# A two-layer decoder on eight cores: later loads of the second attention, key parts on another engine, and GELU's rounding in three steps over two engines

### Which function is being tuned?

```python
# x, ctx: (8, 512, 256); 16 heads of 16; each core has one batch element
x = x + L0_attn(layernorm(x))             # rotary, causal
x = x + L0_xattn(ctx, layernorm(x))       # keys and values from ctx
x = x + L0_ffn(layernorm(x))              # silu(gate) * up, 768 hidden
x = x + L1_attn(layernorm(x))             # ALiBi, causal
x = x + L1_xattn(layernorm(x), ctx, ctx, fside, mask)
x = x + L1_ffn(layernorm(x))
return x

def L1_ffn(x, w1, w2):                    # w1: (1024, 256), w2: (256, 1024)
    h = gelu(bitlinear(x, w1), approximate=False)
    return bitlinear(h, w2)

def bitlinear(x, w):
    return einsum('bsi,oi->bso', quant_act(x), quant_weight(w))

def quant_act(x):
    scale = 127.0 / clip(max(abs(x), axis=-1, keepdims=True), 1e-5, None)
    return clip(round(x * scale), -128.0, 127.0) / scale
```

### What was edited?

At the start, the loads on the sync queue come in another order: the value and output weights of attention 0 and behind them the constants (`mats`, key rows) go out ahead of the second half's rotary table, and the context, the query and key weights and the bias of attention 1 go out only after the transfers that stack unit 0's rows. The value weights of attention 1 go out after those of unit 1. For unit 0 the subtractions that make the key parts (`part1`, `part2`) run on VectorE, no longer on GpSimd.

In the last layer the operation `hround` (maximum, scale, clip, all on VectorE) becomes `hmax` on VectorE, `hscale` on ScalarE and `hclip` on VectorE. Each half has its own buffers for GELU's output and what follows; those of unit 11 lie where the last layer's unquantized weights were, so its GELU waits for the end of their quantization. Twelve products of a block of ones, whose result nobody reads, stand on TensorE between unit 10's hidden products and unit 11's transposition. The numbers of `HURRY`, which weigh the priorities of the operations by kind and unit, are replaced throughout, so that the order on all engines may differ; they are left out below.

```diff
--- before.py
+++ after.py
@@ -52,7 +52,8 @@
 
 E_BANKS = 2
 RING = 5
-LATE_VO = [("stack", 0, "q", 2), ("stack", 0, "k", 2)]
+PARTS_BY_DVE = (0,)
+IDLE = 12
 WARM = 15
 PROBS = 4
 KEPT, TURNED = 6, 3
@@ -208,14 +209,14 @@
              **dict.fromkeys(("scores", "exp", "weigh_v", "weigh_p", "turn_w", "take_w", "values", "save"), "weights"),
              **dict.fromkeys(("gather", "norm_o", "turn_o", "take_o", "out", "add", "residual"), "merge"),
              **dict.fromkeys(("project_v", "take_v"), "v")}
...
     TABLE, SWITCH = {"exp": "exp", "keep": "exp", "silu": "silu", "gelu": "gelu"}, 1300
 
     def __init__(self):
@@ -237,17 +238,17 @@
         op = self.op
         op(("load_x", 0), "sp", 1200, work=2500)
         op(("load_ident",), "sp", 500, after=[("load_x", 0)], work=200)
-        op(("load_qk", 0), "sp", 500, after=[("load_ident",)], work=1900)
-        op(("load_bias", 0), "sp", 500, after=[("load_qk", 0)], work=700)
-        op(("load_rope", 0), "sp", 600, after=[("load_bias", 0)], work=1500)
-        op(("load_x", 1), "sp", 500, after=[("load_rope", 0)], work=1700)
-        op(("load_rope", 1), "sp", 1200, after=[("load_x", 1)], work=1500)
-        op(("load_ctx",), "sp", 1200, after=[("load_rope", 1)], work=1600)
-        op(("load_qk", 1), "sp", 500, after=[("load_ctx",)], work=1900)
-        op(("load_bias", 1), "sp", 500, after=[("load_qk", 1)], work=300)
-        op(("load_consts",), "sp", 2000, after=[("load_bias", 1)], work=1650)
-        op(("load_vo", 0), "sp", 1050, after=[("load_consts",)], work=3500)
-        op(("load_vo", 1), "sp", 1050, after=[("load_vo", 0)] + LATE_VO, work=3500)
+        op(("load_qk", 0), "sp", 500, after=[("load_ident",)], work=3000)
+        op(("load_bias", 0), "sp", 500, after=[("load_qk", 0)], work=1300)
+        op(("load_rope", 0), "sp", 500, after=[("load_bias", 0)], work=900)
+        op(("load_x", 1), "sp", 500, after=[("load_rope", 0)], work=1000)
+        op(("load_vo", 0), "sp", 1500, after=[("load_x", 1)], work=3300)
+        op(("load_consts",), "sp", 1600, after=[("load_vo", 0)], work=3500)
+        op(("load_rope", 1), "sp", 500, after=[("load_consts",)], work=1050)
+        op(("load_ctx",), "sp", 700, after=[("load_rope", 1), ("stack", 0, "q", 2), ("stack", 0, "k", 2)], work=1800)
+        op(("load_qk", 1), "sp", 700, after=[("load_ctx",)], work=3500)
+        op(("load_bias", 1), "sp", 700, after=[("load_qk", 1)], work=800)
+        op(("load_vo", 1), "sp", 1500, after=[("load_bias", 1), ("stack", 1, "q", 2), ("stack", 1, "k", 2)], work=3300)
         for a in (2, 3):
             free = [("out", second_half(a - 2)), ("add", second_half(a - 2))]
             op(("load_qk", a), "sp", 500, free, work=3700)
@@ -304,7 +305,7 @@
                 op(("rope_sin", n, x), "dve", dve(512), [("rope_turn", n, x)])
                 op(("rope_add", n, x), "dve", dve(512), [("rope_sin", n, x)])
                 cast_from = ("rope_add", n, x)
-            sub, cost = ("dve", dve(512)) if x == "q" else ("pool", pool(512))
+            sub, cost = ("dve", dve(512)) if x == "q" or n in PARTS_BY_DVE else ("pool", pool(512))
             op(("cast1", n, x), "act", act(512), [cast_from] + ([("stack", prev, x, part) for part in range(3)] if prev is not None else []))
             op(("part1", n, x), sub, cost, [("cast1", n, x)])
             op(("cast2", n, x), "act", act(512), [("part1", n, x)])
@@ -410,15 +411,19 @@
             n = 2 * TERNARY + half
             op(("xmax", n), "dve", 1450, [("norm", n), ("scale_w",)])
             op(("xround", n), "dve", 985, [("xmax", n)] + ([("turn_q", n - 1)] if half else []))
-            op(("turn_q", n), "pe", 430, [("xround", n)], drain=("take_q", n))
+            if half:
+                op(("idle",), "pe", 2600, after=[("hidden", n - 1, t, c) for t in range(TH) for c in range(2)])
+            op(("turn_q", n), "pe", 430, [("xround", n)], after=[("idle",)] * half, drain=("take_q", n))
             op(("take_q", n), "act", act(512), [("turn_q", n)])
             for t in range(TH):
                 for c in range(2):
                     op(("hidden", n, t, c), "pe", 500, [("take_q", n), ("quant_w", 0, 2)], drain=("gelu", n, t, c))
-                    op(("gelu", n, t, c), "act", 600, [("values", *last_cell(second_half(ALIBI))), ("hidden", n, t, c)] + ([("hround", n - 1, t)] if half else []))
-                op(("hround", n, t), "dve", 3400, [("gelu", n, t, c) for c in range(2)] + ([("turn_h", n - 1, t)] if half else []))
-                op(("turn_h", n, t), "pe", 700, [("hround", n, t)], drain=("take_h", n, t))
-                op(("take_h", n, t), "act", act(1024), [("turn_h", n, t)] + ([("out2", n - 1, t)] if half else []))
+                    op(("gelu", n, t, c), "act", 600, [("quant_w", 1, 2)] * half + [("values", *last_cell(second_half(ALIBI))), ("hidden", n, t, c)])
+                op(("hmax", n, t), "dve", 1950, [("gelu", n, t, c) for c in range(2)])
+                op(("hscale", n, t), "act", act(1024), [("hmax", n, t)])
+                op(("hclip", n, t), "dve", 760, [("hscale", n, t)])
+                op(("turn_h", n, t), "pe", 700, [("hclip", n, t)], drain=("take_h", n, t))
+                op(("take_h", n, t), "act", act(1024), [("turn_h", n, t)])
                 op(("out2", n, t), "pe", 1300, [("take_h", n, t), ("quant_w", 1, 2)], drain=("add2", n, t))
                 op(("add2", n, t), "dve", dve(256), [("out2", n, t)])
                 op(("store", n, t), "sp", 600, [("add2", n, t)], late=1150)
@@ -576,7 +581,7 @@
         self.wg, self.wu = (area[:, i * F * HID0:(i + 1) * F * HID0].rearrange("p (f h) -> p f h", f=F) for i in range(2))
         self.xparts = area[:, 2 * F * HID0:].rearrange("p (a b f c) -> p a b f c", a=2, b=3, f=F)
 
-        area = sb("ffn_area", [P, 2 * F * HID1], F32)
+        area = self.ffn_area = sb("ffn_area", [P, 2 * F * HID1], F32)
         self.wd = area[:, 0:NH0 * D].rearrange("p (h o) -> p h o", h=NH0)
         self.hT = area[:, NH0 * D:NH0 * (D + HALF)].rearrange("p (h c) -> p h c", h=NH0)
         self.silu = area[:, NH0 * (D + HALF):NH0 * (D + HALF) + 4 * HALF].rearrange("p (a c) -> p a c", a=2)
@@ -585,10 +590,11 @@
         self.w1 = sb("w1", [P, F, HID1], BF16)
         self.w2 = sb("w2", [P, NH1, D], BF16)
 
-        old = self.ks[:, 0].rearrange("p h c -> p (h c)")
-        self.h = old[:, 0:4 * HID1].bitcast(F32).rearrange("p (t c) -> p t c", t=TH)
-        self.hq = old[:, 4 * HID1:6 * HID1].rearrange("p (t c) -> p t c", t=TH)
-        self.hqT = old[:, 6 * HID1:8 * HID1].rearrange("p (t h c) -> p t h c", t=TH, h=NH1)
+        old = [self.ks[:, 0].rearrange("p h c -> p (h c)"), self.ffn_area[:].bitcast(BF16)]
+        self.h = [m[:, 0:4 * HID1].bitcast(F32).rearrange("p (t c) -> p t c", t=TH) for m in old]
+        self.hq = [m[:, 4 * HID1:6 * HID1].rearrange("p (t c) -> p t c", t=TH) for m in old]
+        self.hqT = [m[:, 6 * HID1:8 * HID1].rearrange("p (t h c) -> p t h c", t=TH, h=NH1) for m in old]
+        self.magic = sb("magic", [P, 1], F32)
         self.wsum = sb("wsum", [P, 2], F32)
         self.wscale = sb("wscale", [P, 2], F32)
         self.winv = sb("winv", [P, 2], F32)
@@ -977,21 +983,25 @@
                 if self.unmet(act, "values", *last_cell(second_half(ALIBI))):
                     act.wait_ge(*self.ended("values", *last_cell(second_half(ALIBI))))
                 if half_of(n):
-                    if self.unmet(act, "hround", n - 1, t):
-                        act.wait_ge(*self.ended("hround", n - 1, t))
-                nc.scalar.activation(self.h[:, t, c * S:(c + 1) * S], self.bank_of(*op)[:], ACT.Gelu,
+                    if self.unmet(act, "quant_w", 1, 2):
+                        act.wait_ge(*self.ended("quant_w", 1, 2))
+                nc.scalar.activation(self.h[half_of(n)][:, t, c * S:(c + 1) * S], self.bank_of(*op)[:], ACT.Gelu,
                                                  scale=self.xback[:, half_of(n), t:t + 1]).then_inc(done, 1)
+            elif kind == "hscale":
+                t = op[2]
+                if self.unmet(act, "hmax", n, t):
+                    act.wait_ge(*self.ended("hmax", n, t))
+                h = self.h[half_of(n)][:, t]
+                nc.scalar.activation(h, h, ACT.Identity, bias=self.magic[:], scale=self.hst[:, TH * half_of(n) + t, 3:4]).then_inc(done, 1)
             elif kind == "take_h":
                 t = op[2]
                 if self.unmet(act, "turn_h", n, t):
                     act.wait_ge(*self.ended("turn_h", n, t))
-                if half_of(n):
-                    if self.unmet(act, "out2", n - 1, t):
-                        act.wait_ge(*self.ended("out2", n - 1, t))
-                nc.scalar.activation(self.hqT[:, t].rearrange("p h c -> p (h c)"), self.bank_of(*op)[:].bitcast(BF16), ACT.Copy).then_inc(done, 1)
+                nc.scalar.activation(self.hqT[half_of(n)][:, t].rearrange("p h c -> p (h c)"), self.bank_of(*op)[:].bitcast(BF16), ACT.Copy).then_inc(done, 1)
```

(42 more changed lines are left out.)

### What did one profiled run look like?

One profiled execution on the slowest core, in us unless ns is written; L12 is line 12 of the kernel. 1 busy time (PEld: TensorE's weight loads), 2 busy tenths in 40 slices (PEclk: granted clock), 3 DMA queues, 4 the chain that ended last, 5 costly groups with the idle time before them and its releaser, 6 DMA issues.

```text
span 348.2 us, 7593 instructions; the slowest of 8 cores (343.0 to 348.2 us)
## 1 busy us (share of the span) xinstructions
PE 315.9 (91%) x2887; PEld 220.1 (63%) x2888; DVE 271.0 (78%) x623; ACT 218.1 (63%) x486; POOL 84.8 (24%) x88
## 2 busy tenths in 40 slices
PE   7597799999999999999999899999999999997473
PEld 7475466665564455678787665665677777775232
DVE  4749976877987988225245898999899999998795
ACT  2324246677568668761640565577989999992552
POOL 1305302110020011001524200020158556753100
PEclk9969699999999999999999999999999999999989
DMA  5998513044263016004367550003000300000001
GB/s 140 247 177 221 153 49 94 3 85 98 45 177 91 3 24 193 3 2 154 79 178 218 176 131 11 3 4 93 2 2 3 92 3 2 2 1 3 0 0 62
DMA packets 30176, 26.31 MB, mean 76 GB/s; under 512 B 3714, under 2 KB 26402, under 8 KB 30114
## 3 DMA queue, kind: packets, MB, share of 16 engines
q1 hardware_dynamic: 28540, 23.72, 25.3%
q0 software_dynamic: 1600, 2.10, 3.2%
HBM read 13.87 MB, written 0.52 MB: 41 GB/s over the span
## 4 chain that ended last, share of the span: by engine, by line
PE 71%; DVE 14%; DMA 5%; issue 3%; SPq 3%; ACT 3%; POOL 1%; POOLq 0%; ACTq 0%; DVEq 0%
PE bank L1333 12%; PE acc L1403 9%; PE e L1358 9%; PE e L1372 8%; PE bank L1300 5%; PE bank L1437 5%; PE acc L1392 4%; PE bank L1422 4%; DMA weights<-in_w_attn 4%; PE bank L1446 3%; SPq L698 3%; PE bank L1316 2%; PE bank L1410 2%; PE bank L1337 2%; DVE top L1095 2%
## 5 line engine op out<-in xcount | busy, mean ns | idle before, releaser
L1095 DVE TENSOR_REDUCE top<-bank 128x1 f32<-128x512 f32 (+3 forms) x152 | 91.0, 652 | 12.6 <-PE bank L1337 7.0
L916 ACT ACTIVATE probs_area<-e 128x512 f32<-128x512 f32 (+1 forms) x160 | 81.3, 552 | 23.0 <-PE e L1358 12.5
L1333 PE MATMUL bank<-ks,qs 98*128 98x512 bf16 (+3 forms) x256 | 69.4, 347 | 3.6 <-DVE v L1070 1.6
L1358 PE MATMUL e<-qs,ks 101*128 101x256 bf16 (+1 forms) x320 | 53.0, 263 | 1.0 <-ACT probs_area L916 0.5
L829 POOL TENSOR_TENSOR probs_area<-probs_area,gT 128x512 f32<-128x512 f32 x32 | 41.0, 1280 | 43.0 <-ACT probs_area L938 42.8
L931 ACT ACTIVATE gated_area<-bank,top 128x512 f32<-128x512 f32 x64 | 44.6, 713 | 1.5 <-DVE top L1092 1.4
L1092 DVE CUSTOM_DVE_ANT_0 bank<-bank,mneg 128x512 f32<-128x512 f32 x64 | 42.9, 709 | 0.5 <-PE bank L1333 0.5
L1358 PEld LDWEIGHTS e<-qs,ks 101*128 101x128 bf16 x320 | 25.1, 98 | 23.1 <-ACT probs_area L916 9.9
L1403 PE MATMUL acc<-probs_area,v 128*32 128x256 f32 (+1 forms) x640 | 39.4, 364 | 0.0
L1372 PE MATMUL e<-ident,gated_area 128*128 128x128 f32 x256 | 35.9, 277 | 0.2 <-DVE probs_area L1119 0.2
L1333 PEld LDWEIGHTS bank<-ks,qs 98*128 98x128 bf16 x256 | 24.1, 100 | 17.8 <-issue 3.7
(11 more groups left out here) (130 smaller groups left out, 519.0 us busy)
## 6 DMA issues: line engine op xcount, KB each, us to landing
ks<-parts_k SPq DMA_DIRECT2D x42, 128.0 KB, 2.5
qs<-parts_q SPq DMA_DIRECT2D x42, 128.0 KB, 2.4
weights<-in_w_attn SPq DMA_DIRECT2D x8, 512.0 KB, 5.5
ffn_area<-in_w SPq DMA_DIRECT2D x2, 1024.0 KB, 6.5
bias_row<-in_b_attn SPq DMA_DIRECT2D x4, 256.0 KB, 5.9
gT<-in_gT SPq DMA_DIRECT2D x1, 1024.0 KB, 8.0
ks<-gT SPq DMA_DIRECT2D x6, 128.0 KB, 2.5
qs<-gT SPq DMA_DIRECT2D x6, 128.0 KB, 2.4
```

Source lines behind the costliest of these rows:

```text
L916: nc.scalar.activation(self.probs[:, u % PROBS, 2 * i:2 * i + 2, q0:], self.e[(2 * u + i) % E_BANKS][:, :, q0:], ACT.Exp, scale=ISCALE).th ...
L1095: ins = nc.vector.tensor_reduce(out, bank[:, 0:keys * len(heads)].rearrange("p (h c) -> p h c", c=keys), AX.X, ALU.max)
L1333: ins = mm(bank[:, k * keys:(k + 1) * keys], self.qs[0:K_SEARCH, half_of(n), h, qt * P:(qt + 1) * P], self.ks[0:K_SEARCH, attention_of(n) ...
L1358: ins = mm(e[:, hh, q0:], self.ks[0:K_ALL, attention_of(n) % 2, h, kt * P:(kt + 1) * P], self.qs[0:K_ALL, half_of(n), h, q0:], start=hh == ...
```

### How fast was the old version?

| quantity | value |
|---|---|
| three measured times | 354.09, 371.08, 371.58 us (median 371.08) |
| the profiled execution's own time | 350.0 us |
| its span on the slowest core (core 2) | 348.2 us |
| spans of the eight cores | 343.0 to 348.2 us |
| TensorE matmuls busy | 315.9 us, 91% |
| VectorE busy | 271.0 us, 78% |
| ScalarE busy | 218.1 us, 63% |
| GpSimd busy | 84.8 us, 24% |
| share of the chain that ended last | TensorE 71%, VectorE 14%, DMA 5% |
| granted TensorE clock, 15 to 20 us / 330 to 335 us | 0.62 / 0.66 of full speed |

### Faster or slower?

The kernel now needs 1.0% less time.

The changed kernel takes 348.37 us (median of 4 executions, 347.96 to 348.9). The ratio to the kernel before is 0.9899, 95% interval 0.9859 to 0.994: about 1% faster. In some executions of every kernel part of the cores run slower, among them two of the three behind the median of 371.08 us, so the ratio and all readings inside a kernel leave such executions and cores out, and 348 against 371 is no gain of 6%.

The account below looks back on a forecast made before the run. TensorE was taken to bound the body, with time to win only in the first 40 us and last 28 us. Opening 2 us, last layer 2 us, idle products about 0: 350.0 to 354.1 less 4 gives about 348 us, range 343 to 368.

Parts of the forecast that it names:

- The opening: From the start to unit 0's search: starting 5 us earlier, less about 3 us of displaced work, nets 2 us gained.
- displaced projections: Second attention's context projections, which filled idle opening time, move behind unit 0's rows into the dense body; about 3 us lost.
- the netting: Opening against body: 5 us of earlier start less about 3 us of displaced work, counted as 2 us gained.
- The start of the search: Unit 0's attention in the opening: its search was to begin 5 us earlier.
- The row of 16 products (6.23 us): Opening, TensorE: 6.23 us taken as context projections that must then be done in the dense body.
- Held-back loads: Opening: the chain hangs on second attention's query and key weights, landing at 17.87 us; holding them back starts unit 0 sooner.
- The last layer: Last layer's rounding: scale leaves VectorE (3.0 us), ScalarE becomes the limit at 13.2 us; 2 us gained.
- moving the scale: Last layer: four scales of 0.753 us leave VectorE and cost about 1.0 us each on ScalarE.
- The idle products: Last layer, TensorE: they protect the clock but stand off the path; gain about 0.
- The strongest way to the other side: Body: displaced projections and new order stall TensorE some 8 us more, ending near 360 us; slower by over 2% given 0.08.
- The two terms of 2 us: Opening and last layer: each was forecast to gain 2 us, together 4 us.

### Why the forecast of 348 us was near the time and half of its reasons wrong

**The main cause.** The kernel became about 1% faster (ratio 0.9899, interval 0.9859 to 0.994) because its last layer takes less time: from unit 9's residual sum, which ends the last attention, to the end it is 25.0 to 25.1 us before and 22.6 us after on seven of eight cores. On another chip, where all times are longer, the kernel before took 369.08 us. With the last layer's change alone it took 365.66 us; with all the rest alone (new loads, key parts on VectorE, new priority numbers) it took 369.62 us. The mean span of the cores under 352 us says the same: 347.0 us before, 344.8 us with the last layer alone, 347.5 us with all the rest alone and 345.2 us with the whole change. Which of the parts of the rest costs what, no run tells. In the first chip's profiled executions the 2.4 us gained in the last layer less 1.3 us lost ahead of it make 1.1 us of mean span; what is left of the 1% stays open, as told under the number.

**The opening: forecast 2 us gained, measured none.** The prediction had unit 0's search (the first products of its attention) begin 5 us earlier and set 3 us of displaced projections against it. Unit 0's residual sum, which ends its attention, does come 5.3 us earlier (63.0 to 57.7 us, mean of eight cores). But unit 9's comes 1.3 us later (320.2 to 321.5 us), a loss where a gain of 2 us was forecast. The step that failed is the netting. The lead was almost wholly work put off, not idle time removed: up to unit 0's sum TensorE stood idle for 11.2 us before and 11.0 us after, did 5.4 us less, and did 5.9 us more afterwards, where it has hardly a gap. The means of the eight cores are 10.2 and 10.0 us of idle time. The start of the search was mis-sized too: it came 3.3 us earlier in the mean of the cores (30.95 to 27.66 us) and 1.4 us on the slowest (31.33 to 29.96 us), and not 5 us.

The wrong piece was also named as displaced. The row of 16 products (6.23 us) was taken for projections of the context, but its line serves the decoder's own rows too. The timeline of the kernel before shows that only its first 3.78 us are of the context:

```profile
17.91 3.78 PE L1300 MATMUL bank<-ctxT,weights 128*128 128x256 f32 x8 [2.03 <-DMA weights<-in_w_attn]
21.49 4.36 PE L1300 MATMUL bank<-xnT,weights 128*128 128x256 f32 x16
```

The context's key projections stand ahead of unit 0's sum in both kernels (from 17.9 us before, from 37.7 us after). Put off were its 16 value products, 4.0 us, from 43.2 to 73.6 us, and small pieces of search and scores.

**Held-back loads: the collision was real, but not the limit of the old order.** With the context and the second weights issued early and the order of the change otherwise kept, the transfers that stack unit 0's queries took 6.9 us instead of 2.4 us (median of core 2) and its sum came 3.7 us later (mean of four cores each). The kernel before had the collision too (6.2 us) and used it: from 17.9 us on it did 5.7 us of the context's projections and 4.4 us of unit 1's, before unit 0's last rows had arrived. Against it the new opening has as much idle time. The prediction took from the chain, where those weights have 12.49 us of transfer, that waiting for them held unit 0 up. TensorE did wait for them, 2.03 us, but with products of the second attention; unit 0's own had started at 8.78 us (8.34 us after). The first search waits for unit 0's own stacking transfers in both kernels, for 0.30 us before and 4.32 us after. And holding the loads back moved the collision: the transfers of unit 1's queries took 2.5 us with the loads early and 6.1 us with them held back.

**The last layer: forecast 2 us, measured 2.4 us, in another split.** VectorE was the limit there, as forecast, with 19.1 us of work in 25.05 us, and it lost 3.0 us of it. But the prediction put what remains on VectorE at about 12 us, below ScalarE's 13.2 us; it is 16.09 us. So ScalarE is not the busier engine. The prediction gave the whole gain to moving the scale. With the scale put back on VectorE and all else as changed, the stretch took 23.8 us beside 23.2 to 23.3 us at the same clock, so the move is worth 0.5 to 0.6 us on those two cores; longer cores of the same execution hint at more. The scale costs 1.24 us on ScalarE, where 1.0 us was assumed. ScalarE is the limit only in the middle of the layer. In the chain of the kernel after (start, length, what) VectorE holds nearly all from 323.99 to 332.61 us, ScalarE what comes then up to 339.20 us:

```profile
333.78 2.46 ACT ffn_area L988 x4
336.24 1.83 ACT ks L1000 x2
338.06 1.14 ACT ffn_area L995
```

ScalarE's busy time, forecast as 13.2 us, was 13.27 us, but by chance: each scale took 0.24 us more than assumed, while part of unit 10's GELU fell ahead of the stretch. The new numbers give 0.8 us (22.6 us with them, 23.4 us without). The traces show one way: they put the first tile's maximum ahead of unit 11's normalization, into time in which VectorE had waited 1.13 us for GpSimd. What is left of the 2.4 us, about 1 us, would belong to the separate buffers and the order that they allow. No run has them alone, so that part is argued and not shown. The old last layer under the new numbers took 25.3 to 25.4 us, so the numbers help only together with the finer steps.

The Trainium skill, in "ScalarE: Activation LUTs", section "What ACT_TABLE_LOAD costs", gives about 280 ns plus 0.833 ns per element for an ACTIVATE with a pointer as bias, and about 93 ns for a further pointer. An estimate from that page for 1024 elements is 1.23 us. The profile's 1.24 us agrees.

**The idle products: forecast nothing, nearly so.** With one product instead of twelve the stretch was 23.3 us, as with twelve on cores where TensorE ran at half its clock for 6.8 us. The 0.6 us between 23.2 and 22.6 us goes with how long the half clock lasts there, 6.8 or 3.4 us. The prediction's view that TensorE's clock is off the path in this layer is thus right for the old last layer (25.05 us on a core with 3.4 us of it, 25.07 us on one with 6.8 us), where VectorE filled the time, and no longer quite right for the new one.

**The strongest way to the other side did not come.** The prediction had the displaced work open waits of 8 us in the body, the stretch between the two sums, and the time end near 360 us. The body did grow by 6.6 us (from 257.3 to 263.9 us, mean of the cores), but by work that came over: TensorE's idle time in it, which the prediction had put at about nothing, went only from 8.0 to 8.6 us on the slowest cores.

**The number.** The sum started from 350.0 to 354.1 us for the kernel before and took off 4 us; 348 us lies 0.4 us from the measured 348.37. That is luck. The two terms of 2 us were in truth a loss of about 1.3 us and a gain of 2.4 us. On the spans that makes 1.1 us (mean of the cores, 345.3 to 344.2) or 1.6 us (slowest core), less than the 4 us forecast. The rest of the measured ratio, some 2 us, lies in the spread of the kernel before (350.0 us in the profiled execution, 350.5 and 354.09 us in two others, 347.96 to 348.9 us after), which no run here explains. And as a change from the recorded median of 371.08 us, 348 us claims 6%. The prediction left that open in a range up to 368 us, when it ought to have said that its gain was the 4 us and not the 23 us between the two numbers.

### What carries over to other kernels?

An earlier milestone is a gain only if the bounding engine's idle time ahead of it has shrunk. Cut both traces at the same event and compare length less busy time on each side; here 5.3 us of lead held 0.2 us of saved idle time. Where the loads stood in unit 0's way, 2.8 us more idle time stood ahead of the same event, and the lag of 3.7 us stayed up to the end of the last attention (3.8 us). The Trainium skill says in "Perfetto Trace Analysis", section "Optimization Strategy", to look for the gaps between slices on the engine that bounds; the windows here agree, as TensorE's gaps up to the last attention's end did not shrink (19.2 us before, 19.6 us after on the slowest cores) and neither did the time to it.

A late transfer on the chain of waits isn't lost time where the order already puts other work beside it. In a tail that one engine bounds, splitting a long step so that its pieces can stand in that engine's waits may bring as much as moving a piece to another engine; here that is argued (about 1 us beside 0.5 to 0.6 us) and not shown by a run of its own.

### What did the runs show of the hardware?

The latest cores in the opening are those on which TensorE is held at half its clock (1.2 instead of 2.4 GHz) for longest there. In the kernel before, the three slowest cores had 13.6 us of it before 45 us and reached unit 0's sum at 65.5 us; cores with 3.4 us of it reached it at 60.6 and 61.2 us. In the kernel after the two with 13.6 us reached it at 60.0 us, the two with 3.4 us at 55.4 and 56.1 us. That lag of 4 to 5 us is not made up, so the slowest core of both kernels is decided by unit 0's sum. No run changes the clock alone, so how much of the lag it makes and how much the waits ahead of it is open. The Trainium skill, "TensorE: Matmul & The Clock Gate", section "What's actually happening", says that the throttled state is the default and that activity releases it. The traces agree in that the low stretches stand behind the gaps of the opening and in the last layer (on the slowest core before, 2.47 us of work from 10 to 15 us and the low clock from 16.2 us on), and none but one of 3.4 us stands in the dense body of the kernel before.

A scaling of 128x1024 float32 in place costs 0.753 us on VectorE and 1.24 us on ScalarE, where a plain copy of as many bfloat16 elements costs 1.02 us.
